# Three banks for the products and one shared bank for out1 and the dense layers, with the orders of VectorE and ScalarE changed, in a recommender tower

## The diff under test

RING goes from 2 to 3 banks, and the two banks acc0 and acc1 become one bank, acc. In it the out1 of both tiles stand side by side, made in nine places from (7, 1) to (11, 1) where twelve from (6, 0) were used; the first number is the period, counted from the pair's first, the second the place. The halves of the first dense layer follow in periods 12 and 13, the second layer in 14, all at place 1, and the third in 15 at place 0. The eight compares of a tile stand in two periods, four in each. On VectorE the next product (follow) comes behind all other work of a chunk. On ScalarE the relus of the first layer come behind diag, the squares behind the fourth chunk, and the fifth chunk ahead of the x1 copy; the outputs of both tiles are copied at once.

```diff
@@ -39,7 +39,7 @@
 CHUNKS = [(m, n) for n in range(2, OPS) for m in range(2)]
 CH = len(CHUNKS)
 PIECES = CH + 1
-RING = 2
+RING = 3
 KS = PARTS * F
 J = F + 1
 LOOK, SMALLS = 8, 14
@@ -58,11 +58,13 @@
 QB = GB // 2
 
 
-OUT1 = {(6, 0): (0, 0, 6), (6, 1): (0, 6, 13), (7, 0): (0, 13, 19), (7, 1): (0, 19, 26), (8, 0): (0, 26, 32), (8, 1): (0, 32, F),
-        (9, 0): (1, 0, 6), (9, 1): (1, 6, 13), (10, 0): (1, 13, 19), (10, 1): (1, 19, 26), (11, 0): (1, 26, 32), (11, 1): (1, 32, F)}
-OUT0_AT, Z1_AT = (5, 9), (8, 11)
-
-L1_AT, L2_AT, L3_AT = 12, 13, 14
+COMPARE_AT = {(0, 0): 0, (0, 1): 1, (0, 3): 2, (0, 4): 3, (1, 0): 4, (1, 1): 5, (1, 3): 6, (1, 4): 7}
+
+OUT1 = {(7, 1): (0, 0, 10), (8, 0): (0, 10, 20), (8, 1): (0, 20, 29), (9, 0): (0, 29, F),
+        (9, 1): (1, 0, 7), (10, 0): (1, 7, 15), (10, 1): (1, 15, 23), (11, 0): (1, 23, 31), (11, 1): (1, 31, F)}
+OUT0_AT, Z1_AT = (5, 9), 11
+
+L1_AT, L2_AT, L3_AT = ((12, 1), (13, 1)), (14, 1), (15, 0)
 DENSE_AT = 9
 DR = (0, 32, 64)
 KD = DR[2] + K0
@@ -212,7 +214,7 @@
 
         ring = [ps(f"ring{n}", [P, COLS]) for n in range(RING)]
         px = ps("px", [P, COLS])
-        acc = [ps(f"acc{n}", [P, COLS]) for n in range(2)]
+        acc = ps("acc", [P, COLS])
         mid = ps("mid", [P, 3, COLS])
 
 
@@ -395,7 +397,7 @@
                 there, s = of_pair(it, p, DENSE_AT)
                 if there:
                     load_dense(it, s)
-                there, s = of_pair(it, p, L3_AT + 1)
+                there, s = of_pair(it, p, L3_AT[0])
                 if there:
                     wait(sp, y_ready, count(it, 1, s + 1))
                     dst = out_t[it + s] if isinstance(it, int) else \
@@ -473,38 +475,29 @@
                 if more:
                     high(it, nxt, 0)
                     high(it, nxt, 1)
-                for n, at in enumerate(Z1_AT):
-                    mlp, s = of_pair(it, p, at + 1)
-                    if mlp:
-                        wait(act, out1_done, count(it, PAIR, PAIR * s + n + 1))
-                        copy(z1h[:, n, :], acc[n][:, 0:TB]).then_inc(z1_hi, 1)
-                mlp, s = of_pair(it, p, L3_AT + 1)
+                mlp, s = of_pair(it, p, Z1_AT + 1)
                 if mlp:
-                    wait(act, l3_done, count(it, 1, s + 1))
-                    copy(y[:, :], acc[1][0:1, 0:ROWS2]).then_inc(y_ready, 1)
+                    wait(act, out1_done, count(it, PAIR, PAIR * (s + 1)))
+                    copy(z1h[:, :, :], acc[:, 0:ROWS2].rearrange("p (n b) -> p n b", b=TB)).then_inc(z1_hi, 1)
+                mlp, s = of_pair(it, p, L2_AT[0] + 1)
+                if mlp:
+                    wait(act, l2_done, count(it, 1, s + 1))
+                    wait(act, stored, count(it, 16, 16 * s))
+                    for m in range(N2 // P):
+                        op = act.activation(h2[:, m, :], acc[:, m * ROWS2:(m + 1) * ROWS2], ACT.Relu, bias=bt2[:, m:m + 1])
+                    op.then_inc(h2_ready, 1)
                 if more:
                     high(it, nxt, 2)
-                    square(it, nxt)
 
                 def first_relu(s, half):
                     wait(act, l1_done, count(it, 2, 2 * s + half + 1))
                     for a in range(2):
                         m = 2 * half + a
-                        at = acc[half][:, a * ROWS2:(a + 1) * ROWS2]
+                        at = acc[:, a * ROWS2:(a + 1) * ROWS2]
                         act.activation(h1h[:, m, :], at, ACT.Relu, bias=bt1[:, m:m + 1])
                         op = act.activation(at, at, ACT.Relu, bias=bt1[:, m:m + 1])
                     op.then_inc(h1_hi, 1)
 
-                mlp, s = of_pair(it, p, L1_AT + 1)
-                if mlp:
-                    first_relu(s, 1)
-                mlp, s = of_pair(it, p, L2_AT + 1)
-                if mlp:
-                    wait(act, l2_done, count(it, 1, s + 1))
-                    wait(act, stored, count(it, 16, 16 * s))
-                    for m in range(N2 // P):
-                        op = act.activation(h2[:, m, :], acc[0][:, m * ROWS2:(m + 1) * ROWS2], ACT.Relu, bias=bt2[:, m:m + 1])
-                    op.then_inc(h2_ready, 1)
                 if there or done:
                     wait(act, turned, count(it, PB, p + 1))
                 if done:
@@ -514,17 +507,23 @@
                     for b in range(QB):
                         op = act.activation(diag[:, k % 2, :, b, 0:F], src, ACT.Copy, scale=own[:, b:b + 1])
                     op.then_inc(diag_ready, 1)
+                for half, (at, _) in enumerate(L1_AT):
+                    mlp, s = of_pair(it, p, at + 1)
+                    if mlp:
+                        first_relu(s, half)
                 if more:
                     high(it, nxt, 3)
+                    square(it, nxt)
+                    high(it, nxt, 4)
                 if there:
                     wait(act, layer0, count(it, PIECES * PB, PIECES * (k + 1)))
                     copy(x1[:, :], px[:, :]).then_inc(x1_ready, 1)
                 if more:
-                    high(it, nxt, 4)
                     high(it, nxt, 5)
-                mlp, s = of_pair(it, p, L1_AT)
+                mlp, s = of_pair(it, p, L3_AT[0])
                 if mlp:
-                    first_relu(s, 0)
+                    wait(act, l3_done, count(it, 1, s + 1))
+                    copy(y[:, :], acc[0:1, 0:ROWS2]).then_inc(y_ready, 1)
                 if done:
                     wait(act, gram_done, count(it, PB, kx + 1))
                     if kx % BLOCKS == 0:
@@ -631,21 +630,21 @@
             for g in range(len(SPANS)):
                 compare(0, 1, g, range(C))
                 keep_looked(0, 1, g)
-            multiply(0, 0, 0)
-            multiply(0, 0, 1)
-
-            def make(it, k, c, more):
-
-                low(it, k, c)
-                if c + 2 < CH:
-                    multiply(it, k, c + 2)
+            for c in range(RING):
+                multiply(0, 0, c)
+
+            def follow(it, k, c, more):
+
+                if c + RING < CH:
+                    multiply(it, k, c + RING)
                 elif more:
-                    multiply(it, k + 1, c + 2 - CH)
+                    multiply(it, k + 1, c + RING - CH)
 
             for c in range(CH):
-                if c == 3:
+                low(0, 0, c)
+                if c == 4:
                     square_low(0, 0)
-                make(0, 0, c, True)
+                follow(0, 0, c, True)
 
             def period(it, p):
                 more, k = stage(it, p, -1)
@@ -653,12 +652,13 @@
 
                 for c in range(CH):
                     if more:
-                        if c == 3:
+                        low(it, k, c)
+                        if c == 4:
                             square_low(it, k)
-                        make(it, k, c, after)
-                    hot_, t = ahead(it, p, 1)
-                    if hot_ and c >= 2:
-                        compare(it, t, 0, range(2 * c - 4, 2 * c - 2))
+                    for (at, place), chunk in COMPARE_AT.items():
+                        now, t = ahead(it, p, at)
+                        if now and c == place:
+                            compare(it, t, 0, (chunk,))
                     look, t = ahead(it, p, 2)
                     if look and c == 3:
                         keep_looked(it, t, 0)
@@ -667,18 +667,17 @@
                         low_rows = slice(DR[2], KD)
                         wait(dve, dense_hi, count(it, 1, s + 1))
                         dve.tensor_tensor(denseT[low_rows, :], dense[low_rows, :], denseT[low_rows, :].bitcast(F32), ALU.subtract).then_inc(dense_lo, 1)
-                    for n, at in enumerate(Z1_AT):
+                    mlp, s = of_pair(it, p, Z1_AT + 1)
+                    if mlp and c == 1:
+                        wait(dve, z1_hi, count(it, 1, s + 1))
+                        dve.tensor_tensor(z1l[:, :, :], acc[:, 0:ROWS2].rearrange("p (n b) -> p n b", b=TB), z1h[:, :, :].bitcast(F32),
+                                          ALU.subtract).then_inc(z1_lo, 1)
+                    for half, (at, _) in enumerate(L1_AT):
                         mlp, s = of_pair(it, p, at + 1)
-                        if mlp and c == 1:
-                            wait(dve, z1_hi, count(it, PAIR, PAIR * s + n + 1))
-                            dve.tensor_tensor(z1l[:, n, :], acc[n][:, 0:TB], z1h[:, n, :].bitcast(F32),
-                                              ALU.subtract).then_inc(z1_lo, 1)
-                    for half in range(2):
-                        mlp, s = of_pair(it, p, L1_AT + 1)
-                        if mlp and c == (1, 4)[half]:
+                        if mlp and c == 2:
                             wait(dve, h1_hi, count(it, 2, 2 * s + half + 1))
                             m = slice(2 * half, 2 * half + 2)
-                            dve.tensor_tensor(h1l[:, m, :], acc[half][:, :].rearrange("p (m b) -> p m b", b=ROWS2),
```

(35 more changed lines are left out.)

## The computation

```python
e = stack([tbl_f[ids[:, f]] for f in range(39)], axis=1)      # 2048 x 39 x 16
x = e
for W in (W0, W1):                                          # 128 x 39*39, 128 x 128*39
    inter = (x[:, :, None, :] * e[:, None, :, :]).reshape(B, -1, 16)
    x = einsum('bid,hi->bhd', inter, W)
    outs.append(x.sum(axis=-1))                             # out0, out1: 2048 x 128 each
h = concatenate([out0, out1, dense_ctx], axis=1)            # 2048 x 272
h = maximum(h @ W_top1 + b_top1, 0)                         # 512
h = maximum(h @ W_top2 + b_top2, 0)                         # 256
y = h @ W_top3                                              # 1
```

## The kernel as it stood

| what | value |
|---|---|
| time, median of 3 runs | 855.83 us (854.39 to 856.68) |
| profiled execution: its own time, its span | 855.47 us, 853.6 us |
| TensorE busy; granted clock | 701.3 us, 82% of the span; 0.95 |
| VectorE busy | 641.9 us, 75% |
| ScalarE busy | 541.6 us, 63% |
| one ACT copy of a chunk to hi, one product, one lo (means) | 601, 702, 685 ns |
| chain that ended last, by engine | PE 43%, DVE 21%, ACT 14%, issue 10% |

### Profiler output for the unedited kernel

One profiled execution on the slowest core, in us unless ns is written; L12 is line 12 of the kernel. 1 busy time (PEld: TensorE's weight loads), 2 busy tenths in 40 slices (PEclk: granted clock), 3 DMA queues, 4 the chain that ended last, 5 costly groups with the idle time before them and its releaser, 6 DMA issues.

```text
span 853.6 us, 16758 instructions
## 1 busy us (share of the span) xinstructions
PE 701.3 (82%) x5568; PEld 599.1 (70%) x5568; DVE 641.9 (75%) x1061; ACT 541.6 (63%) x1163; POOL 498.5 (58%) x488
## 2 busy tenths in 40 slices
PE   1306867989799888989699887989699887999797
PEld 1305655878678777878578776878578776888686
DVE  4528789898769887798769887798779887788610
ACT  3015576777567684777567685777567685777642
POOL 6777777777777777647773777547773760000000
PEclk9998789999799997999899998999899998999799
DMA  6379896787929695697829695787929693654000
GB/s 169 55 152 249 153 173 144 143 155 149 151 55 148 149 152 122 135 146 159 152 53 151 143 160 112 139 150 150 160 49 142 152 151 96 141 140 124 1 5 1
DMA packets 209048, 109.46 MB, mean 128 GB/s; under 512 B 175596, under 2 KB 185001, under 8 KB 208886
## 3 DMA queue, kind: packets, MB, share of 16 engines
q1 hardware_dynamic: 193170, 104.52, 59.7%
q0 software_dynamic: 15488, 4.00, 6.2%
q10 hardware_dynamic: 356, 0.52, 0.3%
HBM read 99.00 MB, written 9.97 MB: 128 GB/s over the span
## 4 chain that ended last, share of the span: by engine, by line
PE 43%; DVE 21%; ACT 14%; issue 10%; SPq 5%; POOL 3%; DMA 3%; ACTq 0%; DVEq 0%; POOLq 0%
PE acc L780 13%; DVE lo L605 9%; PE mid L764 6%; PE px L736 5%; DVE ring L600 5%; PE acc L808 5%; PE px L737 4%; PE px L738 4%; ACT hi L430 4%; DVE onehot L573 4%; POOL emb L416 3%; ACT diag L515 3%; SPq L323 2%; SPq L345 2%; ACT sq L439 2%
## 5 line engine op out<-in xcount | busy, mean ns | idle before, releaser
L416 POOL DMA_INDIRECT emb<-in_tbl,idx x484 | 498.3, 1030 | 200.9 <-issue 145.2
L430 ACT ACTIVATE hi<-ring 128x512 fp32r<-128x512 f32 x384 | 229.5, 601 | 215.5 <-DVE ring L600 125.0
L605 DVE TENSOR_TENSOR lo<-ring,hi 128x512 fp32r<-128x512 f32 x384 | 263.1, 685 | 111.7 <-ACT hi L430 111.2
L600 DVE TENSOR_TENSOR ring<-ops 128x512 f32<-128x512 f32 x384 | 269.6, 702 | 44.7 <-DMA ops<-eT 26.9
L736 PE MATMUL px<-hi,w0h 128*128 128x512 f32 x384 | 160.0, 417 | 0.0
L780 PE MATMUL acc<-gram,w1T 128*128 128x128 f32 x1248 | 158.5, 278 | 0.2 <-ACT h L506 0.2
L780 PEld LDWEIGHTS acc<-gram,w1T 128*128 128x128 f32 x1248 | 149.4, 191 | 11.8 <-issue 8.3
L737 PE MATMUL px<-hi,w0l 128*128 128x512 f32 x384 | 153.1, 399 | 0.0
L738 PE MATMUL px<-lo,w0h 128*128 128x512 f32 x384 | 151.9, 396 | 0.0
L764 PE MATMUL mid<-diag,xT 64*128 64x160 f32 x1024 | 93.9, 326 | 57.9 <-ACT diag L515 34.7
L764 PEld LDWEIGHTS mid<-diag,xT 64*128 64x128 f32 x1024 | 78.1, 199 | 69.6 <-issue 64.9
(11 more groups left out here) (67 smaller groups left out, 627.3 us busy)
## 6 DMA issues: line engine op xcount, KB each, us to landing
ops<-eT SPq DMA_DIRECT2D x465, 156.0 KB
emb<-in_tbl,idx POOLq DMA_INDIRECT x484, 5.4
ops<-eT SPq DMA_DIRECT2D x155, 44.0 KB
eT<-emb SPq DMA_DIRECT2D x14, 312.0 KB
eT<-emb SPq DMA_DIRECT2D x14, 296.0 KB
idb<-in_idsT SPq DMA_DIRECT2D x16, 256.0 KB
w1T<-in_W1T SPq DMA_DIRECT2D x1, 2496.0 KB, 15.3
ops<-eT SPq DMA_DIRECT2D x24, 78.0 KB
```

The source lines that it names most:

```text
L416: pool.indirect_dma_start(out=emb[:, n, f, :], out_offset=None, in_=tables[f], in_offset=bass.IndirectOffsetOnAxis(ap=idx[:, n, f:f + 1], ...
L430: return act.activation(dst, src, ACT.Copy)
L600: dve.tensor_tensor(ring[c % RING][:, :], ops[:, b, n, columns(k)], ops[:, b, m, columns(k)], ALU.mult).then_inc(product, 1)
L605: dve.tensor_tensor(lo[:, c, :], ring[c % RING][:, :], hi[:, c, :].bitcast(F32), ALU.subtract).then_inc(lo_ready, 1)
```

## On the chip

The kernel now needs 5.0% less time.

The kernel after takes 812.92 us (median of 4 runs, 811.61 to 814.35) against 856.25 us of the kernel before (854.39 to 857.16) in the same comparison: 43.3 us less, a ratio of 0.9497 with a 95% interval of 0.947 to 0.9524. The profiled execution took 811.77 us, its span is 809.9 us.

A forecast was written before the change was run, and what follows sets the result against it. TensorE was taken to bound the kernel, with VectorE close behind. From 855.8 us, about 43 saved over eight pairs (net 5.5 each) and 3 lost at the end gave 816, taken as 820 us, range 803 to 846.

The forecast's parts named there:

- TensorE bounds the stretch and VectorE is close behind: Steady stretch: of 94 to 95 us per pair, TensorE is busy 83.9 and VectorE 77.4; about 11 are TensorE stalls.
- The h1l and diag stalls: One period per pair: 6.4 us of TensorE stalls leave about 1 us at each of two places, saving 4.4.
- putting diag ahead of the relus: ScalarE: diag (1.22 us) first, the four relu passes (about 1.7 us) behind it, removes the diag stall.
- Emb and onehot: Spread compares and keep_looked ahead of the next product save half of emb and all of onehot: 2.1 us per pair.
- The late squares: Squares behind diag, low part at chunk 4: 1 us per pair charged for them and the later x1.
- the prediction's way to slower: Late squares hold every period's start by 1.5 us: 12 us per pair against 6.5 saved, near 895 us; slower 0.08.
- The end: Last 47 us, 40.4 busy: lose about 3 us, as layer one's halves follow each other through one bank.
- The sum: Whole kernel: 855.8 - 43 + 3 = 816 us, taken as 820 since VectorE's work leaves less room in a shorter pair.
- seven times 5.5: 5.5 us is the net saving forecast per pair of tiles, about 43 us over eight pairs.

## Afterwards

### Why the prediction was nearly right, and where its reasons were not

Predicted were 820 us with a range of 803 to 846; measured were 812.92 us. The direction, the size and the place of the main gain were right. Several of the reasons were not, and that the sum came so near is in part luck: its errors balance.

The main cause: TensorE bounds the kernel, and before the change it stood still 11.1 us per pair of tiles, 7.0 of them in one period (the sixth of eight), first 3.0 us for diag (ScalarE's scaled copies, which the last matmuls of a block need) and then 4.0 us for h1l (the low part of the first dense layer's output, made by VectorE, which layer two needs), after which layer two ran in part at half clock. The change leaves 0.4 us of these 7.0 and puts 2.4 us of waits for the squares and 0.75 us for y (the copy of the third layer's output, which must leave the one shared bank before the next out1) in return; with the stalls for the one-hot looked up fields (emb and onehot) 2.2 us less, stalls fall by 5.7 us per pair (22.7 over four), and the clock at 1.00 in place of 0.96 gives 1.2 us (4.9 over four). That is 6.9 us per pair. The parts do not add up one by one: moving h1l alone in the kernel before gave 23.8 us, and all of the change but its third product bank gave 16.3 us (838.9 against 855.1).

- **That TensorE bounds the stretch and VectorE is close behind** held, and the second half was stronger than it was used. Of the 5.4 us that TensorE still waits per pair, 4.7 are for VectorE, all in the periods of layers one and two. Where VectorE stood still longer there, TensorE did too: with two product banks VectorE waited 13.6 us for relus in 355 us and not 5.4, and TensorE's stalls rose from 5.4 to 7.6 us per pair.
- **The h1l and diag stalls, 6.4 us per pair, would fall to 2.** They were 7.0 and fell to 0.4. The h1l part is shown in the kernel before: moving that one instruction from chunk 4 to chunk 2 took its stall away and gave 831.3 us in place of 855.1; these 23.8 us are more than half of the 43.3. The change with that h1l late again was not tried.
- **That putting diag ahead of the relus is what removes the diag stall and gains** was wrong. With that order added to the earlier h1l the kernel before kept half of the stall (1.5 of 2.9 us per pair) and became slower (837.9 against 831.3 us), and with it undone in the change the kernel became faster (806.0 against 812.9 us) though diag then cost 0.8 us per pair. The relus behind diag make VectorE wait for what they write (h1h) in the middle of its in-order list, 1.35 us per pair (5.4 over four), and what stands behind that is late. The squares, which the prediction did not count there, hold diag up as well: put ahead of it again in the change, they brought back 1.4 us per pair.
- **The third bank had no term of its own.** The prediction dealt with orders only. With two product banks and all else of the change the time was 838.9 us, 26 us more: stalls are 2.2 us per pair longer and the busy time at the lower clock 1.6 to 2.9. TensorE waits for no product in either. As the waits read, the bank acts through ScalarE, which otherwise waits for products (38.6 us in 355 us, none with three banks) and is then late for diag and the relus, so that VectorE is late too, the stall for emb is 2.7 us and not 1.8, and the clock falls. What a third bank would bring under the orders of before was not tried.
- **Emb and onehot, 2.1 us per pair** (4.05 to 1.85 measured, 2.2) was right in size, and the half of its reason that was tried did not hold: with all eight compares back in one period the onehot stall did not come back, the stalls of the sixth pair stayed at 5.4 us, and the time was 815.8 us, which the intervals do not tell from 812.9. The other half, that the looked up parts are summed ahead of the next product, was not tried by itself.
- **The late squares, a charge of 1 us per pair,** showed as 2.4 us of stalls, 0.9 and 1.5 us at two of the eight periods. So the prediction's way to slower, 1.5 us at the start of every period, did not come. Nor can the 2.4 us be had back by the old place: with the squares put back early the time rose to 834.5 us, as TensorE ran 1.0 us further ahead in two periods and lost 4.6 us in one stall for emb in the next. We read the sq wait as the place where TensorE meets the limit of VectorE.
- **The clock was left out of the sum.** It gave 1.2 us per pair. The Trainium skill, page "TensorE: Matmul & The Clock Gate", part 1, says that TensorE's clock follows how busy it has lately been, with 1.2 GHz as the lower level. This case agrees: in the kernel before, the granted clock read 0.50 of 2.4 GHz from about 514 to 520 us, behind a stall of 2.9 us and in and behind one of 4.1.
- **The end, 3 us more.** In the last 47 us the busy time fell from 40.4 to 38.4 us, so 2.0 us more of it is idle. The second half of layer one waits 2.4 us for the first there, with nothing to do between them; layer two waits 2.4 us for layer one too, but did so before the change as well.
- **The start had no term.** TensorE's first block starts 3.4 us later. The first product itself is 0.9 us later, as it waits for a transfer; from there to the first block are 9.1 us and not 6.5, 7.5 with the squares early and 8.5 with two product banks, so it is mostly the later low part of the squares and in part the third product that VectorE makes first.

The sum, 816 us, was 3 us high by errors that balance. The seven full pairs took 47.8 us less where seven times 5.5 is 38.5, in part by the clock and in part by about 4 us of out1's matmuls that now run behind the seventh pair; against that stand the start, 3.4 us more, and the last pair with the end, 0.7 us more where 2.5 less was reckoned. Two of the prediction's products are slightly off: eight times 5.5 us is 44 and not 43, and the way to slower, 12 less 6.5 us in eight pairs, ends near 900 and not 895 us.

### What to carry to other kernels

When several engines each run an in-order list, look for the instruction that is ready early and stands late: here a relu was done 6.4 us before the low part that TensorE waited for was begun. Ask of an engine with 80% busy time not only whether TensorE waits for it, but what it itself waits for: VectorE's waiting in the middle of a loaded stretch came back as TensorE's, at a different line. Without 1.35 us of it per pair TensorE stalled 1.4 us less, and with 2.1 us more TensorE stalled 2.2 us more and its busy time grew by 1.6 to 2.9 us at the lower clock. One more buffer can pay although the bounding engine never waits for that buffer. The Trainium skill, page "Perfetto Trace Analysis", section "Optimizing Tensor Performance", advises turning the groups of matmuls through PSUM banks so that reading one out overlaps the next group; here products of VectorE turn through the banks, and the third bank was worth 26 us in the change.

### What the runs showed of the hardware

- A stall under 3 us can cost as much again. At stalls of TensorE of 2.7 us (two product banks) the clock fell to 0.50, and TensorE's busy time in a pair was 85.1 to 86.4 us where 83.5 is the same work at full clock, 1.6 to 2.9 us more. At stalls of 4.6 us (squares early) it was 1.1 to 1.9 us more. The same stalls do not always do it: in the change, stalls of 1.8 and 1.5 us in one period left the clock at 1.00 in the sixth pair, and in the third pair it fell to 0.89 for that period, which took 14.9 us and not 13.4.
- On VectorE, a product that rewrites the bank which the instruction just ahead has read starts 0.72 us after that one's start, and a low part behind an independent product after 0.61 us (602.77 to 603.49, and 602.16 to 602.77 us in the kernel before). Behind a low part of h1, which reads another bank, a product starts after 0.60 us (575.22 to 575.82 us in the kernel after), and a compare behind a low part after 0.60 us too. So with something between the two the 0.1 us is hidden; that is a small part of what the moved follow may bring, and was not measured by itself.
